# A four-layer decoder stack on eight cores: values of the first pair projected earlier, first cross bias as one product of 33 rows, beginning by halves

## The diff under test

In full attention (layers 1 and 2) the first pair's values are projected right behind its first projections, ahead of its row maxima, and ScalarE copies them out ahead of the key steps. In layer 0's cross attention the low part of the bias row moves to partition 32 of the same tile, whose other rows GpSimd zeroes, so that one product of 33 rows takes the place of two products of one row; the idle products and the order of the products behind them change as well. In the beginning the first keys are projected, copied and combined by halves of the tokens, the input's two halves are loaded through two queues, and several small steps move. In the feed-forward part the second half's turn goes ahead of the last value products of the first half.

```diff
 # full attention, PE
 def attention(l):
     first_projections(first)
+    values(first)
     pe.wait_ge(kv2_done, 2 + 2 * l + 2)
     row_max(first, 0)
 ...
         scores(c, 0)
         if i == 0:
             row_max(c + 1, 0)
-            values(c)
 # full attention, ACT
     act.activation(K_step[:, first % 2, :], ps[:, X_BANK, 0:T - 128], ACT.Copy).then_inc(k_hi, 1)
+    v_out(first)
     key_steps_hi(first)
 ...
-        if i == 0:
-            v_out(c)
 # first cross bias
-bias_hi, bias_lo = QX0s[0:1, 0, :], QX0s[0:1, 1, :]
+bias_parts = QX0s[0:33, 0, :]
+bias_hi, bias_lo = bias_parts[0:1, :], bias_parts[32:33, :]
 ...
     for t in range(TB):
-        pe.matmul(ps[:, S0 + t, :], ones_r[0:1, :], bias_hi, start=True, stop=False)
-        pe.matmul(ps[:, S0 + t, :], ones_r[0:1, :], bias_lo, start=False, stop=False)
-        idle_ones(X_BANK, 2)
+        pe.matmul(ps[:, S0 + t, :], ones_r[0:33, :], bias_parts, start=True, stop=False)
+        if t >= 1:
+            idle_ones(X_BANK, 1)
 ...
     turn_half(ln_nth(n, CROSS, 0), CROSS, 0)
     pe.wait_ge(o_done, half_nth(n, 0))
-    fold_keys_values(n, 0, range(0, 3))
+    fold_keys_values(n, 0, range(0, 4))
+    pe.wait_ge(o_done, half_nth(n, 1))
+    idle_ones(F1, 2)
+    cross_scores(0, (0,))
     turn_half(ln_nth(n, CROSS, 1), CROSS, 1)
-    for k in range(2):
-        cross_scores(k)
-    fold_keys_values(n, 0, range(3, PAIRS))
-    idle_ones(F1, 2)
+    cross_scores(0, (1,))
+    cross_scores(1)
+    fold_keys_values(n, 0, range(4, PAIRS))
+    idle_ones(F1, 4)
 ...
     turn(1)
+    if n == 0:
+        idle_ones(S0, 2)
     outs(0)
 # feed-forward, PE
     values(0, 0)
-    values(0, 1)
     if n == 0:
         idle_ones(F0, 4)
     turn_half(ln_nth(n, FF, 1), FF, 1)
+    values(0, 1)
 # the beginning, loads
+sp.dma_start(x[:, half_rows(1), :], x_dram[:, half_rows(1), :]).then_inc(x_loaded[1], 16)
 sp.dma_start(cst[:, :], consts).then_inc(consts_loaded, 16)
 ...
-for k in range(2):
-    act.dma_start(x[:, half_rows(k), :], x_dram[:, half_rows(k), :]).then_inc(x_loaded[k], 16)
+act.dma_start(x[:, half_rows(0), :], x_dram[:, half_rows(0), :]).then_inc(x_loaded[0], 16)
 # the beginning, PE
+def first_k_proj():
+    pe.wait_ge(wqk_loaded[0], 16)
+    for half in range(2):
+        dst = ps[:, (X_BANK, F0)[half], half_cols(half)]
+        pe.wait_ge(ln_hT, half + 1)
+        pe.matmul(dst, wqk[:, 0, 128:256], hT[:, half_cols(half)], start=True, stop=False)
+        if half == 0:
+            pe.wait_ge(masks_done, 1)
+            pe.wait_ge(setup_done, 1)
+        pe.matmul(dst, onehot[:, :], tmr[:, half_cols(half)], start=False, stop=True)\
+          .then_inc((first_half_ready, k0_ready)[half], 1)
 ...
-idle_ones(M0 + 1, 17)
+idle_ones(M0 + 1, 13)
 pe.wait_ge(consts_loaded, 32)
-for k in range(2):
-    turn_half(ln_nth(-1, ATTN, k), ATTN, k)
-idle_ones(M0 + 1, 6)
-pe.wait_ge(masks_done, 1)
-pe.wait_ge(setup_done, 1)
-pe.wait_ge(ln_hT, 2)
-k_proj0(0)
+turn_half(ln_nth(-1, ATTN, 0), ATTN, 0)
+idle_ones(M0 + 1, 1)
+turn_half(ln_nth(-1, ATTN, 1), ATTN, 1)
+first_k_proj()
 q_proj0(0)
-idle_ones(M0 + 1, 12)
+k_proj0(1)
+idle_ones(M0 + 1, 7)
 pe.wait_ge(bf_done, 2)
-for m in range(0, 2):
-    row_max0(m)
-k_proj0(1)
-for m in range(2, 4):
+for m in range(0, 4):
     row_max0(m)
 values0()
-row_max0(4)
+for m in range(4, ROUNDS0 - 1):
+    row_max0(m)
 q_proj0(1)
-for m in range(5, ROUNDS0):
-    row_max0(m)
+row_max0(ROUNDS0 - 1)
 # the beginning, ACT
-k_high0(0)
-k_turned0(0)
+for half in range(2):
+    first_keys_out(half)     # high and turned part of one half
 q_high0(0)
 q_turned0(0)
+act.activation(KZ[:, 2, :, :].rearrange("p j k -> p (j k)"), pool_pad[:, 0:1].to_broadcast([128, G0 * T]),
+               ACT.Copy).then_inc(zeroed_kz[2], 1)
 # the beginning, DVE
-first_keys(0)
-first_queries()
-first_keys(1)
+first_keys(0, ALL)
+first_keys(1, LOWER)
+first_queries()
+first_keys(1, UPPER)
 # the beginning, POOL: the memset of KZ[:, 2] goes, the load of the key mask and the bias of the rows move back
```

More of the change, by code:

```diff
@@ L197, in decoder_stack_kernel @@
         cross_bias = room[0:1, 12800:13312]
-        bias_hi, bias_lo = QX0s[0:1, 0, :], QX0s[0:1, 1, :]
-        bias_cut = sem("bias_cut")
+        bias_parts = QX0s[0:33, 0, :]
+        bias_hi, bias_lo = bias_parts[0:1, :], bias_parts[32:33, :]
+        bias_cleared, bias_cut = sem("bias_cleared"), sem("bias_cut")
         OT0 = room[:, 13312:13824]
@@ L233, in decoder_stack_kernel @@
         consts_loaded, masks_loaded, w0_loaded = sem("consts_loaded"), sem("masks_loaded"), sem("w0_loaded")
-        keep_loaded = sem("keep_loaded")
+        keep_loaded, ctx_mask_loaded = sem("keep_loaded"), sem("ctx_mask_loaded")
         x_loaded = [sem("x0_loaded"), sem("x1_loaded")]
@@ L240, in decoder_stack_kernel @@
         zeroed_kz = [sem(f"zeroed_kz{u}") for u in range(RING)]
-        first_half_keys = sem("first_half_keys")
+        first_half_keys, first_half_ready, first_half_hi = (sem(name) for name in (
+            "first_half_keys", "first_half_ready", "first_half_hi"))
         setup_done, ones_written = sem("setup_done"), sem("ones_written")
@@ L504, in _ @@
             pool.memset(sel[:, :], 0.0).then_inc(zeroed, 1)
-            with nc.allow_non_contiguous_dma(reason="a mask of one byte per token, tokens onto partitions"):
-                pool.dma_start(km8[:, :], tgt_mask.rearrange("a (t p) -> p (a t)", p=128)).then_inc(keep_loaded, 16)
             for part in mcol0:
@@ L649, in _ @@
             shifts(0)
-            pool.wait_ge(keep_done, 1)
-            pool.memset(KZ[:, 2, :, :].bitcast(f32), 0.0).then_inc(zeroed_kz[2], 1)
+            with nc.allow_non_contiguous_dma(reason="a mask of one byte per token, tokens onto partitions"):
+                pool.dma_start(km8[:, :], tgt_mask.rearrange("a (t p) -> p (a t)", p=128)).then_inc(keep_loaded, 16)
             shifts(1)
@@ L657, in _ @@
             pool.memset(V2b[:, :, :], 0.0).then_inc(setup_done, 1)
-            bias_of(ln_nth(-1, ATTN, 1), r0[:, 1, :])
             for u in range(2, NG):
@@ L665, in _ @@
                         zero_diagonal(u, SCORED0.index(k + 1))
+                    if (u, k) == (0, 3):
+                        bias_of(ln_nth(-1, ATTN, 1), r0[:, 1, :])
+                    if (u, k) == (2, 3):
+                        pool.wait_ge(m0_done, 3)
+                        pool.memset(bias_parts.bitcast(f32), 0.0).then_inc(bias_cleared, 1)
                     fill.upto(step0(u, k))
@@ L678, in _ @@
         def _(act):
-            for k in range(2):
-                act.dma_start(x[:, half_rows(k), :], x_dram[:, half_rows(k), :]).then_inc(x_loaded[k], 16)
+            act.dma_start(x[:, half_rows(0), :], x_dram[:, half_rows(0), :]).then_inc(x_loaded[0], 16)
             act.dma_start(tm8, tgt_mask).then_inc(masks_loaded, 16)
-            act.dma_start(em8[:, :], enc_mask).then_inc(masks_loaded, 16)
+            act.dma_start(em8[:, :], enc_mask).then_inc(ctx_mask_loaded, 16)
             act.wait_ge(zeroed, 1)
@@ L692, in finish_half, with first_keys_out @@
                    .then_inc(done, 1)
+            def first_keys_out(half):
+                src, cols = ps[:, (X_BANK, F0)[half], half_cols(half)], half_cols(half)
+                act.wait_ge((first_half_ready, k0_ready)[half], 1)
+                act.activation(XH[:, cols], src, ACT.Identity, bias=wqk[:, 0, 257:258])
+                act.wait_ge(shift_done, 1)
+                act.activation(Xt[:, cols], src, ACT.Identity, bias=qk_shift[:, 0, 1:2], scale=tK)\
+                   .then_inc((first_half_hi, k0_hi)[half], 1)
             def k_high0(u):
@@ L1065, in k_part, with first_keys @@
                                          op0=ALU.mult, op1=ALU.add).then_inc(k0_done, 1)
-            def first_keys(half):
-                dve.wait_ge(k0_hi, 1)
+            def first_keys(half, heads):
+                dve.wait_ge((first_half_hi, k0_hi)[half], 1)
                 dve.wait_ge(zeroed_kz[0], 1)
                 cols = half_cols(half)
-                for j in range(G0):
+                for j in heads:
                     own = slice(32 * j, 32 * j + 32)
@@ L1075, in first_keys @@
                                                    scalar=sK[own, :], in1=Xt[own, cols], op0=ALU.mult, op1=ALU.add)
-                ins.then_inc(k0_done if half == 1 else first_half_keys, 1)
+                if heads[-1] == G0 - 1:
+                    ins.then_inc(k0_done if half == 1 else first_half_keys, 1)
             def first_queries():
@@ L1125, in early @@
                 yield 4
+                dve.wait_ge(ctx_mask_loaded, 16)
                 steps.add(dve.tensor_scalar(em[:, :], em8[:, :], -BIG, None, ALU.mult))
@@ L1144, in cut_cross_bias @@
                 dve.wait_ge(cross_bias_done, 1)
+                dve.wait_ge(bias_cleared, 1)
                 dve.tensor_scalar(bias_hi, cross_bias, 1.0, None, ALU.mult).then_inc(bias_cut, 1)
@@ L1470, in _ @@
```

(32 more changed lines are left out.)

## What the kernel has to compute

```python
# each of the four layers
h = layernorm(x); q, k, v = heads(h @ Wq), heads(h @ Wk), heads(h @ Wv)
x = x + softmax(q @ k.T * scale) @ v @ Wo      # layer 0: causal, key mask, biases
h = layernorm(x); q, k, v = heads(h @ Wq2), heads(ctx @ Wk2), heads(ctx @ Wv2)
x = x + softmax(q @ k.T * scale) @ v @ Wo2     # layer 0: mask and bias over 32 context tokens
h = layernorm(x)
x = x + ffn(h)                                 # layer 0: GELU; layers 1 to 3: GEGLU
```

## Where the time went without the edit

| what | before |
|---|---|
| time, median of 3 runs | 468.6 us (468.04 to 468.69) |
| profiled execution: its own time | 469.09 us |
| its span on the slowest core (core 2) | 467.4 us |
| spans of cores 0, 4, 6, granted clock 1.000 | 463.2, 464.4, 463.5 us |
| spans of cores 1, 2, 3, 5, granted clock 0.993 | 466.6, 467.4, 466.9, 467.0 us |
| span and clock of core 7 | 465.7 us, 0.996 |
| busy, slowest core | PE 94%, PEld 61%, DVE 65%, ACT 52%, POOL 48% |
| chain that ended last, by engine | PE 75%, DVE 10%, ACT 7%, POOL 3%, issue 3% |

### Profiler output for the unedited kernel

How to read it: one execution, slowest core, us unless ns; L and a number is a source line. 1 busy time by engine, 2 the same in 40 slices (tenths; PEclk the granted TensorE clock), 3 DMA queues, 4 the chain that set the end, 5 groups by cost and what they waited for, 6 DMA issues and landing times.

```text
span 467.4 us, 7572 instructions; the slowest of 8 cores (463.2 to 467.4 us)
## 1 busy us (share of the span) xinstructions
PE 439.7 (94%) x2854; PEld 284.3 (61%) x2854; DVE 305.9 (65%) x682; ACT 241.9 (52%) x406; POOL 223.8 (48%) x214
## 2 busy tenths in 40 slices
PE   9889999989899999999889899999999989999986
PEld 6555645578555555553678655555553668977764
DVE  4888734464967777653776877777651684787843
ACT  4456663264565566553163566666554065357723
POOL 6344255243066778886242255778889151200000
PEclk9999999799999999999999999999999999999999
DMA  4258602101720000003300340000000000200000
GB/s 107 76 127 139 174 1 52 39 0 28 203 87 1 0 1 1 1 2 88 72 22 2 91 152 0 1 1 1 1 1 0 2 0 1 68 1 2 1 1 6
DMA packets 11015, 18.20 MB, mean 39 GB/s; under 512 B 1379, under 2 KB 9284, under 8 KB 10308
## 3 DMA queue, kind: packets, MB, share of 16 engines
q1 hardware_dynamic: 10400, 17.46, 14.8%
q10 hardware_dynamic: 548, 0.26, 0.2%
q0 software_dynamic: 32, 0.00, 0.0%
HBM read 16.87 MB, written 0.07 MB: 36 GB/s over the span
## 4 chain that ended last, share of the span: by engine, by line
PE 75%; DVE 10%; ACT 7%; POOL 3%; issue 3%; DVEq 0%; POOLq 0%; ACTq 0%
PE ps L1770 11%; PE ps L1751 10%; PE ps L1533 4%; PE ps L1728 3%; PE ps L1655 3%; PE ps L1710 3%; PE ps L1605 3%; PE ps L1973 3%; PE ps L1790 2%; PE ps L2015 2%; PE ps L1991 2%; POOL Psum L618 2%; PE ps L1573 2%; PE ps L2129 2%; PE ps L1659 2%
## 5 line engine op out<-in xcount | busy, mean ns | idle before, releaser
L862 ACT ACTIVATE room<-ps 128x1024 f32<-128x1024 f32 x64 | 65.6, 1024 | 59.8 <-PE ps L1751 31.7
L1277 DVE TENSOR_REDUCE mcol<-ps 128x2 f32<-128x1024 f32 x64 | 77.5, 1220 | 23.9 <-PE ps L1728 23.7
L517 POOL TENSOR_TENSOR rstd<-veps,mhalf 128x2 f32<-128x2 f32 (+1 forms) x22 | 15.1, 689 | 115.0 <-DVE veps L1048 114.9
L618 POOL TENSOR_TENSOR Psum<-Psum,room 128x1024 f32<-128x1024 f32 x28 | 66.8, 2386 | 2.0
L1770 PE MATMUL ps<-room,V 128*64 128x512 f32 x256 | 62.4, 606 | 0.0
L614 POOL TENSOR_TENSOR Psum<-room 128x1024 f32<-128x1024 f32 x16 | 38.1, 2384 | 33.8 <-ACT room L862 19.2
L1533 PE MATMUL ps<-ones_r 128*128 128x512 f32 x112 | 36.9, 457 | 1.1 <-POOL ones_r L500 1.1
L1751 PE MATMUL ps<-QK,KD 64*128 64x512 f32 x192 | 34.0, 431 | 1.6 <-ACT room L862 1.3
L1751 PE MATMUL ps<-QK 64*128 64x512 f32 x192 | 34.4, 408 | 0.9 <-ACT Um L775 0.9
L1770 PEld LDWEIGHTS ps<-room,V 128*64 128x64 f32 x256 | 15.3, 136 | 29.7 <-issue 28.9
L729 ACT ACTIVATE room<-ps 128x1024 f32<-128x1024 f32 (+2 forms) x24 | 21.0, 880 | 15.9 <-PE ps L1605 15.9
(11 more groups left out here) (277 smaller groups left out, 1002.2 us busy)
## 6 DMA issues: line engine op xcount, KB each, us to landing
wraw<-in_w_attn SPq DMA_DIRECT2D x3, 1024.0 KB, 7.8
wx<-in_w_cross SPq DMA_DIRECT2D x3, 1024.0 KB, 9.7
wc<-in_w_ctx SPq DMA_DIRECT2D x3, 768.0 KB, 6.3
wf<-in_w_ff SPq DMA_DIRECT2D x3, 768.0 KB, 8.1
wvo_even<-in_w_attn SPq DMA_DIRECT2D x2, 1024.0 KB, 9.7
room<-in_w_attn SPq DMA_DIRECT2D x1, 1024.0 KB, 9.4
wf<-in_w SPq DMA_DIRECT2D x1, 768.0 KB, 6.4
QK<-hTl SPq DMA_DIRECT2D x12, 64.0 KB, 2.2
```

The source lines that it names most:

```text
L618: pool.tensor_tensor(Psum[:, :, :], Psum[:, :, :], Pt[:, c % 2, s, :, :], ALU.add)\
L862: act.activation(Pt[:, c % 2, s, :, :], ps[:, S0:S0 + 2, :], ACT.Exp, scale=SCALE).then_inc(s_exp, 1)
L1277: dve.tensor_reduce(mcol[:, :, t], ps[:, bank:bank + 2, :], X, ALU.max, negate=True).then_inc(d_max, 1)
```

## On the chip

Change in run time: -1.6%.

| what | before | after |
|---|---|---|
| time, median | 468.64 us (4 runs) | 462.83 us (4 runs, from 458.88) |
| ratio of the times | | 0.9844, 95% interval 0.9813 to 0.9875 |
| profiled execution, its time and span | 469.09, 467.4 us | 458.88, 457.2 us (core 1) |
| busy, slowest core | PE 94%, DVE 65% | PE 95%, DVE 67% |
| chain that ended last | PE 75%, DVE 10% | PE 72%, DVE 13% |

One of the four runs after, at 498.46 us, was disturbed: it is in the median of 462.83 us but not in the ratio, and the other three are 458.88, 461.89 and 463.78 us. The ratio makes 7.3 us of 468.6. A second comparison on another chip gave 0.9842 (0.9820 to 0.9864), median 462.14 us.

What follows compares the result with a forecast made beforehand. Each of four places has its own bound: VectorE in the beginning, TensorE at a dipped clock at the cross bias, TensorE's waits in full attention. The terms sum to 9.6 us, 9 taken off: 459.6 us, range 457.0 to 464.0.

Steps and rivals of the forecast that it cites:

- the four sources: Beginning 3.0 us, first cross bias 4.5 us, full attention 1.8 us, feed-forward turn perhaps 0.3 us; sum 9.6 us.
- The beginning: Start of kernel, bounded by VectorE: keys by halves and fewer idle products bring row maxima some 3 us earlier; 3.0 us.
- The cross bias: Layer 0's cross attention: fewer bias and idle products, maxima near 84.5 us; 4.5 us, about 2.3 us on cores without dip.
- The first values moved ahead: Full attention: values fill TensorE's 0.93 us wait for the queries' high part; 0.9 us in each of two layers, 1.8 us.
- The feed-forward turn: Feed-forward part: the turn goes ahead of one pair of value products, perhaps 0.3 us in all.
- some of the early gain should be lost: After the beginning: weights and key copies still arrive by their own time, so 9 us is taken off, not 9.6.
- The strongest way to be slower: Beginning and bias: fewer idle products leave TensorE at half clock, costing over 12 us, ending near 471 us; slower 0.04.

Runs made afterwards that it cites:

- the second profiled run: The changed kernel unaltered, run again beside the variant with the key mask's load issued early, on the same chip: ratio 0.9842, median 462.14 us.

## Afterwards

### Why the prediction was right in its direction and sources, and where it was off

The forecast was 459.6 us and faster; 462.83 us were measured, inside the range of 457.0 to 464.0. The direction and the four sources were right; the loss that the forecast takes off their sum was sized far too small.

**The main cause.** Four separate savings shorten every core. On cores whose granted clock stayed at 1.000 they add up, each measured by itself: 3.4 us in the beginning (kernel with the new beginning alone, 460.4 against 463.8 us), 2.1 us in full attention (461.7 us with the values' move alone), 1.95 us at the cross bias (461.9 us with that part alone) and 0.4 to 0.8 us in the feed-forward part (456.2 us with it undone). That is 7.9 to 8.3 us, and all together gave 7.9 to 8.4. The metric is the slowest of eight cores. Its span shortened by 6.9 us in the first comparison (467.1 to 460.2 us) and by 6.8 in the second.

**The beginning: forecast 3.0 us.** It was 3.4 us on cores at full clock, and worth almost nothing by itself in the time: ratio 0.9982 (0.9954 to 1.0010), and 0.7 us on the slowest core. Cores with a mean clock of 0.993 gained 3.3 us as well (463.5 against 466.8 us), but in eight of ten runs the slowest core now stood lower, at 0.989 or 0.985, where it had stood at 0.993 before.

**The cross bias: forecast 4.5 us on the core that dipped, 2.3 us on one that did not.** The second was 1.95 us, and with this part alone the slowest core gained 3.7 us for the 4.5. The forecast put this stage, from the first bias product to the first cross maximum, at 5.8 us at full clock. On the profiled cores that kept it, the stage went from 7.4 us to 5.4, a little better than forecast. But the change doesn't assure that clock: it makes the dip rarer and shorter, and a core that dips still needs 7.0 to 7.1 us there, against up to 10.4 before. With one product of 33 rows, alone or with the other parts, 8 of 40 profiled cores had their clock at 1.2 GHz in this stage, for about 3.5 us each; with two products of one row, 24 of 32, for 3 to 7 us each. In the changed kernel's first profiled run the slowest core still spent 78 to 82 us at a mean granted clock of 0.57.

**The first values moved ahead: forecast 1.8 us.** 2.1 us. TensorE had waited 0.93 us for the queries' high part; that wait now holds nearly all of the 1.05 us of value products, and the first scores no longer hold 1.16 us of them.

**The feed-forward turn: forecast 0.3 us.** 0.4 to 0.8 us.

**The step that missed: "some of the early gain should be lost", sized at 0.6 us.** Added up as the forecast does, with what each term measured (3.4, 3.7, 2.1 and about 0.6 us), the four make 9.8 us, and the slowest core gained 6.9: the loss was some 2.9 us. Its kind was right, weights that arrive by their own time, but a late load costs more than its lateness. In the profiled run before, the value products of layer 0 started at 18.75 to 20.05 us on the eight cores, and the last of their weights had landed at 13.3 to 17.7 us, at least 1.5 us ahead on each core. Now TensorE is ready for them at about 16.7 us, and in the two profiled runs of the changed kernel they landed at 14.9 to 18.4 us: the need moved ahead by 3 us and the landing did not. On four cores of the second profiled run the products began at 17.7 to 18.5 us. Being up to 1.8 us late is only a part of it. On three of those four the granted clock fell to 1.2 GHz behind the wait. Two were 3.4 us late at the first bias product, and one of them, which dipped again there, was 5.0 us late at the first cross maximum. It ended at 460.5 us, and the cores that started on the values by 17.3 us at 455.6 to 456.1.

One such core in eight sets the time, 462.25 us in that run, where a core at full clock would give 457 (455.4 and 1.7). That the same happened in the runs of 461.89 and 463.78 us is argued and not shown: their slowest cores had mean clocks of 0.993 and 0.989, but neither run has a profile. The profiled one, at 458.88 us, had no fall of the clock at the value products. Its slowest core dipped at the bias only, and with a span of 457.2 us against 467.1 nothing of the 9.8 us was lost.

The strongest way to be slower was half clock for long in the beginning and at the bias, after fewer idle products. The clock did fall in both places, far more briefly. In the beginning it fell only behind a wait for weights. Whether the idle products that were left out have a part in that was not tried, and the wait alone doesn't settle it: of two cores that waited 1.6 us, one kept its clock.

The Trainium skill, "TensorE: Matmul & The Clock Gate", Part 1: The HAM clock gate, says that a monitor gates TensorE's clock by how busy it has been of late, and that the window in which it looks runs free, so that the same kernel differs from run to run. The core that ended at 460.5 us agrees: behind an idle stretch of 1.61 us its products take 2.02 us in place of 1.08. Another core of that run, idle for 1.62 us in the same place, kept its clock, which is part of the same scatter. The stage of the bias agrees only as to the scatter: with two products of one row TensorE shows 2.00 us busy of every 2 us while its clock goes from 1.00 to 0.50, so that here busy time as the profile counts it did not keep the clock.

### What to carry to other kernels

When the metric is the slowest of several cores, read each core's span and clock: a gain of 3.4 us on undisturbed cores was invisible in the time, because in most runs one core lost more to a low clock than any had before. Before an early stage is shortened, look on every core at how long its weights have been there when they are first used. Here that was 1.5 to 6.3 us, a change of 3 us turned it into a wait on some cores, and the clock that fell behind the wait cost as much again. Small products that can share one pass of TensorE, such as two rows of a split bias, are worth joining also for the clock: here it fell on 8 of 40 profiled cores with the joined product and on 24 of 32 with two.

### What the hardware showed that I had not expected

- The clock fell in the bias stage without any idle time of TensorE: on 8 of 8 profiled cores of the changed kernel with two products of one row for each tile, on 6 of 8 with two of 33 rows, on 1 or 2 of 8 with one of 33 rows. Whether it is the number of such products or the length of the stage was not separated; nor why the new beginning alone raised the share of cores below full clock from 65 of 104 to 64 of 80.
- Where a load of 512 elements of one byte is issued goes with how late the other loads are. Issued at 1.4 us it landed after 5.5 to 8.1 us, the queue that waits for the first projection's weights went on at 7.3 to 9.9 us, and the last 96 KB of layer 0's weights took 5.1 to 6.6 us. Issued at 6.6 to 7.4 us it landed after 7.5 to 11.3, the queue went on at 6.3 to 7.0, and the 96 KB took 6.4 to 10.2. That the small load holds the others up is argued from these times; it wasn't taken away.
- Loading the input's halves through two queues brought the statistics hardly forward: the first start at 4.02 us in the median of the eight cores after the change (3.54 to 4.36) and at 4.10 before (3.96 to 4.49). The Trainium skill, "DMA: Bandwidth & Descriptors", says under "Issuing engines are not separate DMA queues" that this only saves time on the sequencers; this trace agrees.
